# Four spectral transformer layers: the feed-forward half one pipeline step later, and the two output biases added to the rows by GpSimd in place of bias matmuls

## The diff under test

TensorE, ScalarE and VectorE take `hidden`, `gelu`, `out` and `add_gelu` of step p-3 where they took p-2; the second normalization and its transposition stay at p-2. TensorE runs `hidden` ahead of `to_frequencies`, and both ahead of `project`; `out` stands before the second `project_differences`. ScalarE runs `gelu` right after `turned`, ahead of `evict`. The two bias matmuls go; POOL adds each bias to the rows in SBUF, at the end of its body, after the rows have been read by their normalization, and VectorE's two additions wait for that as well. The biases are loaded to all 128 partitions. Four bodies instead of two are unrolled at the start of each layer, and one more at the end of all.

```diff
--- before.py
+++ after.py
@@ -2216,14 +2216,14 @@
     for g in range(-3, 0):
         at(g)
     for layer in range(H1.LAYERS):
-        for c in range(2):
+        for c in range(4):
             at(layer * SEQS + c)
-        with eng.Fori(1, SEQS // 2 - 2) as j:
+        with eng.Fori(2, SEQS // 2 - 2) as j:
             for u in range(2):
                 body(Place(layer, j * 2 + u, u))
         for c in range(SEQS - 4, SEQS):
             at(layer * SEQS + c)
-    for g in range(2):
+    for g in range(3):
         at(H1.STEPS + g)
 
 
@@ -2241,9 +2241,9 @@
 
     t = {"d_ln": sb("ln", [P, LAY, 4]), "d_qkv_w": sb("qkv_w", [P, LAY, 3 * WRAP]),
          "d_qkv_b": sb("qkv_b", [1, LAY, 3 * WRAP]), "d_proj_w": sb("proj_w", [P, LAY, D]),
-         "d_proj_b": sb("proj_b", [1, LAY, D]), "d_fc_w": sb("fc_w", [P, LAY, 4 * D]),
+         "d_proj_b": sb("proj_b", [P, LAY, D]), "d_fc_w": sb("fc_w", [P, LAY, 4 * D]),
          "d_fc_b": sb("fc_b", [1, LAY, 4 * D]), "d_mp_w": sb("mp_w", [P, LAY, HB, D]),
-         "d_mp_b": sb("mp_b", [1, LAY, D]), "hartley": sb("hartley", [P, P]), "filter": sb("filt", [P, SEQ])}
+         "d_mp_b": sb("mp_b", [P, LAY, D]), "hartley": sb("hartley", [P, P]), "filter": sb("filt", [P, SEQ])}
     done = ctx.enter_context(nc.semaphore("spec_loaded"))
 
     def load(sp):
...
@@ -2341,6 +2340,7 @@
         hamilton = signal("hamilton", HAM)
         w_mm, w_ev, z_mm, filtered = (signal(n, 1) for n in ("w_mm", "w_ev", "z_mm", "filtered"))
         y_mm, m_mm, y_add, m_add = (signal(n, 1) for n in ("y_mm", "m_mm", "y_add", "m_add"))
+        proj_biased, mp_biased = signal("proj_biased", 1), signal("mp_biased", 1)
         h_mm, h_ev = signal("h_mm", 2), signal("h_ev", 2)
 
         pool_turns, vector_turns = sem("pool_turns"), sem("vector_turns")
...
@@ -2421,7 +2420,12 @@
 
         @block.gpsimd
         def _(pool):
-            for s in (pow_a, pow_c, diffed):
+            def add_bias(p, b, read, done):
+                pool.wait_ge(read.sem, read.at(p.g, ST))
+                pool.tensor_tensor(two(p), two(p), b[:, p.layer, :].unsqueeze(1).to_broadcast([P, ST, D]),
+                                   ALU.add).then_inc(done.sem, 1)
+
+            for s in (pow_a, pow_c, diffed, proj_biased, mp_biased):
                 s.start(pool)
 
             def differences(p):
@@ -2449,6 +2453,10 @@
                     power(p.on(3), mv_a, mv_a_done, veps_a, less_a, rstd_a, shift_a, pow_a, xn_a_done)
                 if p.on(-1).real():
                     power(p.on(-1), mv_c, mv_c_done, veps_c, less_c, rstd_c, shift_c, pow_c, xn_c_done)
+                if p.real():
+                    add_bias(p, proj_b, xn_a_done, proj_biased)
+                if p.on(-2).real():
+                    add_bias(p.on(-2), mp_b, xn_c_done, mp_biased)
 
             steps_of_all_layers(pool, body)
 
@@ -2486,18 +2494,13 @@
                 pe.wait_ge(filtered.sem, filtered.at(p.g - 1, 1))
                 pe.matmul(ps_w[:, 1, :], hartley[:], wT[:], start=True, stop=True).then_inc(z_mm.sem, 1)
 
-            def bias(b, p):
-                pe.matmul(attn_y, one[0:1, :], b[0:1, p.layer, :].unsqueeze(1).to_broadcast([1, ST, D]),
-                          start=True, stop=False, skip_group_check=True)
-
             def back(p):
                 pe.wait_ge(y_add.sem, y_add.at(p.g - 1, 1))
-                pe.wait_ge(m_add.sem, m_add.at(p.g - 2, 1))
-                bias(proj_b, p)
+                pe.wait_ge(m_add.sem, m_add.at(max(p.g - 3, -2) if isinstance(p.g, int) else p.g - 3, 1))
                 pe.wait_ge(filtered.sem, filtered.at(p.g, 1))
                 for t in range(ST):
-                    end = pe.matmul(attn_y[:, t, :], z[:, t * P:(t + 1) * P], head_proj[:, p.layer, :], start=False,
-                                    stop=(t == ST - 1), skip_group_check=True)
+                    end = pe.matmul(attn_y[:, t, :], z[:, t * P:(t + 1) * P], head_proj[:, p.layer, :], start=True,
+                                    stop=True)
                 end.then_inc(y_mm.sem, 1)
 
             def hidden(p):
@@ -2511,14 +2514,13 @@
                     end.then_inc(h_mm.sem, 1)
 
             def out(p):
-                pe.wait_ge(y_add.sem, y_add.at(min(p.g + 1, H1.STEPS - 1) if isinstance(p.g, int) else p.g + 1, 1))
+                pe.wait_ge(y_add.sem, y_add.at(min(p.g + 2, H1.STEPS - 1) if isinstance(p.g, int) else p.g + 2, 1))
                 pe.wait_ge(m_add.sem, m_add.at(p.g - 1, 1))
-                bias(mp_b, p)
-                for b in range(HB):
-                    pe.wait_ge(h_ev.sem, h_ev.at(p.g, b // 2 + 1))
-                    for t in range(ST):
+                for t in range(ST):
+                    for b in range(HB):
+                        pe.wait_ge(h_ev.sem, h_ev.at(p.g, b // 2 + 1))
                         end = pe.matmul(attn_y[:, t, :], hT[:, b, t * P:(t + 1) * P], mp_w[:, p.layer, b, :],
-                                        start=False, stop=(t == ST - 1 and b == HB - 1), skip_group_check=True)
+                                        start=(b == 0), stop=(b == HB - 1))
                 end.then_inc(m_mm.sem, 1)
 
             def project(p, t):
@@ -2535,28 +2537,27 @@
                           stop=True).then_inc(d_mm.sem, 1)
 
             def body(p):
-                here, ahead, behind = p.real(), p.on(2).real(), p.on(-2).real()
+                here, ahead, behind = p.real(), p.on(2).real(), p.on(-3).real()
                 if p.on(-1).real():
                     back(p.on(-1))
                 if ahead:
                     turn_normal_a(p.on(2))
                 if here:
                     turn(p)
+                if behind:
+                    hidden(p.on(-3))
+                if here:
+                    to_frequencies(p)
                 if ahead:
                     project(p.on(2), 0)
                     project(p.on(2), 1)
-                if here:
-                    to_frequencies(p)
+                    project_differences(p.on(2), 0)
+                if p.on(-2).real():
+                    turn_normal_c(p.on(-2))
                 if behind:
-                    turn_normal_c(p.on(-2))
-                if ahead:
-                    project_differences(p.on(2), 0)
-                if behind:
-                    hidden(p.on(-2))
+                    out(p.on(-3))
                 if ahead:
                     project_differences(p.on(2), 1)
-                if behind:
-                    out(p.on(-2))
 
             steps_of_all_layers(pe, body)
 
@@ -2629,17 +2630,16 @@
                     normal_a(p.on(2))
                 if here:
                     turned(p)
+                if p.on(-3).real():
+                    gelu(p.on(-3))
                 if ahead:
                     evict(p.on(2))
+                    differences(p.on(2), 0)
                 if behind:
                     normal_c(p.on(-2))
                 if ahead:
-                    differences(p.on(2), 0)
                     turns_of(p.on(2))
                     differences(p.on(2), 1)
-                if behind:
-                    gelu(p.on(-2))
-                if ahead:
                     cosines(p.on(2))
 
             steps_of_all_layers(act, body)
@@ -2732,10 +2732,12 @@
 
             def add_attention(p):
                 dve.wait_ge(y_mm.sem, y_mm.at(p.g, 1))
+                dve.wait_ge(proj_biased.sem, proj_biased.at(p.g, 1))
                 dve.tensor_tensor(two(p), attn_y, two(p), ALU.add).then_inc(y_add.sem, 1)
 
             def add_gelu(p):
                 dve.wait_ge(m_mm.sem, m_mm.at(p.g, 1))
+                dve.wait_ge(mp_biased.sem, mp_biased.at(p.g, 1))
                 dve.tensor_tensor(two(p), attn_y, two(p), ALU.add).then_inc(m_add.sem, 1)
 
             def body(p):
@@ -2763,8 +2765,8 @@
                     part_turns(p.on(2))
                 if next_one:
                     components(p.on(1))
-                if p.on(-2).real():
-                    add_gelu(p.on(-2))
+                if p.on(-3).real():
+                    add_gelu(p.on(-3))
                 if next_one:
                     multiply_last(p.on(1))
 
...
```

More of the change, by code:

```diff
@@ L2294, in spectral_layers @@
         x = sb("y", [P, TILES, D])
-        one = sb("one", [1, P])
         less = sb("less", [1, P])
@@ L2354, in _ @@
             def _(dve):
-                dve.memset(one[:], 1.0)
                 dve.memset(less[:], -1.0 / D)
@@ L2998 @@
         "d_proj_w": turned(np_in[e + "aproj_w"], 1, 0, 2),
-        "d_proj_b": np_in[e + "aproj_b"][None].copy(),
+        "d_proj_b": rows(np_in[e + "aproj_b"]),
         "d_fc_w": turned(np_in[e + "fc_w"], 1, 0, 2),
@@ L3002 @@
         "d_mp_w": turned(np_in[e + "mproj_w"].reshape(LAY, H1.HB, P, D), 2, 0, 1, 3),
-        "d_mp_b": np_in[e + "mproj_b"][None].copy(),
+        "d_mp_b": rows(np_in[e + "mproj_b"]),
         "hartley": np.kron(hartley(H1.H), hartley(H1.HD)).astype(f32),
```

## What the kernel has to compute

```python
def _attention(x, aw, ab, pw, pb):
    qkv = (x @ aw + ab).reshape(B, S, H, 3 * HD)
    q, k, v = jnp.split(qkv, 3, axis=-1)
    qk = _hamilton(_to_quaternion(q), _to_quaternion(k))
    qkv_p = _hamilton(qk, _to_quaternion(v))      # x, difference, rolled, cos
    f = jnp.fft.fftn(qkv_p.astype(jnp.complex64), axes=(-3, -2))
    out = jnp.fft.ifftn(f * _spectral_filter(S), axes=(-3, -2)).real
    a = out[..., 0] * (1.0 + 0.1 * _modulation(S))
    return a.reshape(B, S, E) @ pw + pb

def _layer(x, p):
    ln1w, ln1b, aw, ab, pw, pb, ln2w, ln2b, fw, fb, mw, mb = p
    x = x + _attention(_layernorm(x, ln1w, ln1b), aw, ab, pw, pb)
    h = _layernorm(x, ln2w, ln2b)
    h = jax.nn.gelu(h @ fw + fb, approximate=False) @ mw + mb
    return x + h
```

## Where the time went without the edit

| what | value |
|---|---|
| time, median of 3 runs | 3730.17 us (3725.27 to 3736.18) |
| profiled execution | 3742.66 us, its span 3740.9 us |
| busy over the span | PE 2732.8, DVE 2262.5, ACT 1739.0, POOL 1384.7 us |
| busy in 2900 to 3400 us, inside the spectral layers | PE 412.66, DVE 414.62, ACT 354.08, POOL 246.26 us |
| granted TensorE clock there | 0.91 of full speed |
| bias matmuls (L2490) there | PE 29.7 us (x68) for `proj_b`, 22.9 us (x66) for `mp_b` |
| POOL 128x255 subtraction (L2430), mean of 64 | 860 ns |

### Its profile

The page is one execution under the profiler, slowest core; times in us unless marked ns, Lnnn a source line. Parts: engine busy times, 40 slices in busy tenths (PEclk is TensorE's granted clock), DMA queues, the critical chain, the costliest instruction groups (busy, mean ns, idle before and its releaser), DMA issues. The chain is left out here.

```text
span 3740.9 us, 67125 instructions
## 1 busy us (share of the span) xinstructions
PE 2732.8 (73%) x15772; PEld 2046.5 (55%) x15773; DVE 2262.5 (60%) x7419; ACT 1739.0 (46%) x4688; POOL 1384.7 (37%) x1758
## 2 busy tenths in 40 slices
PE   4777777760688454099688888879688888888878
PEld 2555555550687343088555555555366666666655
DVE  4676677763343455144455555546678888888864
ACT  3555555540233111033255555542477767667642
POOL 2222222225100442600066776751345445454421
PEclk7777777775899675599788898888689989889889
DMA  5000000000111111111100000010000000000000
GB/s 163 1 1 1 1 1 1 1 1 34 38 39 40 27 24 6 45 40 40 44 7 6 7 9 6 7 40 0 1 0 1 1 0 1 0 1 1 0 1 23
DMA packets 74229, 61.55 MB, mean 16 GB/s; under 512 B 11620, under 2 KB 66628, under 8 KB 73511
## 3 DMA queue, kind: packets, MB, share of 16 engines
q1 hardware_dynamic: 65448, 42.00, 3.8%
q0 software_dynamic: 8576, 17.58, 1.9%
HBM read 34.70 MB, written 24.84 MB: 16 GB/s over the span
## 5 line engine op out<-in xcount | busy, mean ns | idle before, releaser
L1896 POOL TENSOR_SCALAR grp_e<-grp_e,grp_inverse 128x256 f32<-128x256 f32 (+1 forms) x512 | 381.9, 764 | 153.6 <-DVE grp_inverse L2114 153.1
L2015 ACT ACTIVATE grp_e<-grp_s_all,grp_low 128x256 f32<-128x256 f32 (+1 forms) x512 | 229.3, 449 | 248.9 <-DVE grp_low L2094 245.8
L2094 DVE CUSTOM_DVE_ANT_0 grp_s_all<-grp_ps_s,grp_table 128x256 f32<-128x256 f32 (+1 forms) x512 | 172.8, 355 | 98.8 <-PE grp_ps_s L1947 75.4
L2520 PE MATMUL spec_ps_y<-spec_mp_w,spec_hT 128*128 128x128 f32 x1024 | 145.3, 300 | 114.1 <-ACT spec_hT L2620 114.1
L682 PE MATMUL moe_ps_n<-ident,moe_row 128*128 128x128 f32 x148 | 45.0, 304 | 250.0 <-DMA moe_row<-slots_in 249.6
L749 DVE TENSOR_TENSOR moe_hiddenT<-moe_silu,moe_ps_b 128x512 f32<-128x512 f32 x146 | 100.3, 687 | 203.8 <-PE moe_ps_b L690 195.3
L2430 POOL TENSOR_TENSOR spec_dT<-spec_xT_a 128x255 f32<-128x255 f32 x64 | 55.1, 860 | 426.4 <-ACT spec_xT_a L2584 426.4
L2520 PEld LDWEIGHTS spec_ps_y<-spec_mp_w,spec_hT 128*128 128x128 f32 x1024 | 130.6, 206 | 139.6 <-ACT spec_hT L2620 138.6
L1109 PE MATMUL mix_ps_t<-ident,mix_p_all 128*128 128x128 f32 x384 | 113.9, 356 | 110.7 <-DVE mix_p_all L1377 110.4
L1947 PE MATMUL grp_ps_s<-grp_xT,grp_qT 64*128 64x256 f32 (+1 forms) x1024 | 172.4, 419 | 30.4 <-DVE grp_low L2094 29.6
L1087 PE MATMUL mix_ps_s<-mix_kx,mix_qT 128*128 128x144 f32 (+1 forms) x532 | 184.4, 440 | 9.4 <-ACT mix_qT L1196 8.6
(11 more groups left out here) (368 smaller groups left out, 8216.0 us busy)
## 6 DMA issues: line engine op xcount, KB each, us to landing
moe_row<-slots_in SPq DMA_DIRECT2D x150, 64.0 KB, 1.8
slots_out<-moe_out SPq DMA_DIRECT2D x144, 64.0 KB, 1.6
slots_in<-zeros SPq DMA_DIRECT2D x1, 4800.0 KB, 18.5
moe_w<-in_moe_w SPq DMA_DIRECT2D x2, 2048.0 KB, 10.2
slots_in<-moe_rows_in,moe_slot_now POOLq DMA_INDIRECT x128, 2.2
out<-x SPq DMA_DIRECT2D x1, 2048.0 KB, 8.7
one_found<-slots_out,one_slot_now POOLq DMA_INDIRECT x76
grp_found<-slots_out,grp_slot_now POOLq DMA_INDIRECT x64
```

Source lines behind the costliest of these rows:

```text
L1896: pool.tensor_scalar(e[:, t, h, 0:keys(t)], e[:, t, h, 0:keys(t)], inverse[:, t, h:h + 1], None, ALU.mult).then_inc(shared.sem, 1)
L2015: act.activation(e[:, t, h, 0:keys(t)], s_all[:, h % 4, 0:keys(t)], ACT.Exp, bias=low[:, t, h:h + 1], scale=-1.0, accum_out=total[:, t, h: ...
L2094: dve.tensor_tensor_reduce(s_all[:, h % 4, 0:keys(t)], ps_s[score_bank(t, h // 2, fronted)][h % 2][:, 0:keys(t)], table[:, h, P * t:P * t ...
L2520: end = pe.matmul(attn_y[:, t, :], hT[:, b, t * P:(t + 1) * P], mp_w[:, p.layer, b, :], start=False, stop=(t == ST - 1 and b == HB - 1), s ...
```

## Forecast, written ahead of the run

It took VectorE, waiting 2.1 us per roughly 15 us step for `out`, as the bound, with the feed-forward half as each step's tail. Terms -134 + 51 + 5 = -78 us gave 3652 us, between 3605 and 3710.

## Measured

Run time went down by 0.65%.

| | time, median | ratio to the kernel before | 95% interval |
|---|---|---|---|
| before | 3730.17 us | 1 | |
| after | 3704.33 us (3703.97 to 3713.21) | 0.9935 | 0.9919 to 0.9951 |

The account below looks back on a forecast made before the run.

Parts of the forecast that it names:

- the 78 us that were forecast: Whole kernel: -134 us of wait removed, +51 us of wait back, +5 us for an extra body, sum -78 us.
- What removes the wait: VectorE's wait for `out`: 2.1 us per step, all removed by taking it one step later, at most 134 us.
- What comes back on the path to `whole`: VectorE's wait for `whole`: about 0.4 us, 1.5 us in lower-clock steps, 0.8 us on the mean, 51 us in all.
- the slack of 1.8 us: From the end of `last`, ScalarE ends `whole` after 7.1 us; VectorE asks for it after 8.9 us.
- where the prediction had 2.6: Work put ahead of `project` on the path to `whole`: `hidden` 1.99 us, `to_frequencies` about 0.6 us.
- one fast step of 7.1 us: ScalarE's path from the end of `last` (3100.02) to the end of `whole` (3107.09), the basis of the slack.
- the forecast 0.8: Mean new VectorE wait for `whole` per step, 0.8 us, 51 us in all.
- The failed step: POOL's bias additions: about 1.7 us more per step, fitting its idle time; the bias matmuls' own time is then slack.
- the strongest way to end slower: TensorE idles about 3 us before `turn`; clock falls every step, transposes and `hidden` take 3.4 us longer, 3826 us in all.
- `back` off the path: Between `last` and `turn`: `back` and its bias matmul no longer stand there, an estimated 0.4 us.
- The extra body at the end: One more body at the end of all, an estimated cost of 5 us.

## Looking back

### Why the prediction had the direction and missed the size

**The main cause.** GpSimd's two additions of biases were priced at nothing, and they cost most of what the rest of the change gained. With them alone left out (and the biases with them) the kernel took 3642 us, a ratio of 0.9749 or 94 us, more than the 78 us that were forecast; with them it is 0.9935, 26 us measured. With the shift of the feed-forward half alone, and the biases by matmul as before, it took 3676 us, a ratio of 0.9839 or 60 us. With the bias part alone, without the shift, it took 3707 us, 0.9919 or 30 us. So each part is worth something, but the whole is worth less than the shift alone, and no more than the bias part alone, within their intervals.

**What removes the wait: right.** The prediction said that VectorE waits 2.1 us per step for `out`, the second product of the feed-forward half, and that this wait would go. It went completely.

**What comes back on the path to `whole`: right in kind, too small in size.** `whole` is a buffer that ScalarE writes late in a step and VectorE's `part_turns` reads; the path to it runs from VectorE's `last` through TensorE's `turn`, `to_frequencies` and `project`. The prediction said that TensorE's `hidden` ahead of `project` would use up the slack of 1.8 us in the path to it and bring back a wait of 0.8 us on the mean. In the full change the wait is 1.46 us, against 0.1 before. Read off the timelines, on the mean of 32 to 35 steps (us, from the end of `last`):

| kernel | `turn` begins | `turn` takes | until `project` ends | until `whole` ends | whole path | VectorE ready for it |
|---|---|---|---|---|---|---|
| before | 0.77 | 1.41 | 2.38 | 3.45 | 8.0 | 9.05 |
| shift alone | 0.95 | 1.37 | 4.53 | 3.26 | 10.1 | 9.45 |
| full change | 0.21 | 1.96 | 5.08 | 3.28 | 10.5 | 9.12 |
| full change, four unused matmuls | 0.06 | 1.31 | 4.53 | 3.27 | 9.2 | 8.98 |

`hidden` and `to_frequencies` ahead of the end of `project` cost 2.15 us at the mostly high clock of the shift alone, where the prediction had 2.6. Two other things made the path longer than forecast: it started from one fast step of 7.1 us where the mean before was 8.0, and `turn` and the matmuls up to `project` became 0.6 and 0.55 us slower in the full change than in the shift alone, at a lower clock. With the shift alone the wait is 0.69 us, near the forecast 0.8, but by luck: the path is 10.1 us there, and the wait is that short because VectorE itself comes 0.4 us later than before, mostly through a product that takes 1471 ns instead of 1205 beside a GpSimd subtraction that was there all along.

**The failed step: "POOL gains about 1.7 us per step but has idle time for it; the bias matmuls' own time is then slack".** POOL is GpSimd. It had the time, but its addition slows the VectorE instruction beside it. `part_turns` went from 953 to 1164 ns on the mean and the first subtraction of `components` from 683 to 913 ns, 0.44 us per step or 28 us, right behind the wait for `whole`, where nothing takes it up. With the additions left out both durations are back at 958 and 684 ns. They also cost time through TensorE: a longer VectorE instruction ahead of `add_gelu` delays `back`, which writes the same bank, and so lengthens TensorE's idle piece. With the additions left out that piece was 2.6 us instead of 3.07, and the wait for `whole` fell from 1.46 to 0.89 us without any edit of TensorE's work, another 36 us. In the kernel before, with the bias part alone, the same loss (682 to 1214 ns for one instruction) stands ahead of the wait for `out` and is taken out of that wait. The Trainium skill has this on its page "SBUF — State Buffer", section "SBUF: two separate sides": VectorE and GpSimd hold one pair of ports in turn, for the length of an instruction, and a VectorE instruction with two SBUF inputs waits in full for a GpSimd one that reads SBUF and started first. By that rule the subtraction would end one own duration after POOL's addition; in the trace it ends 0.54 us after it, and it takes 0.68 us alone, so the trace agrees nearly.

**The same step missed the clock.** The bias matmul took 0.69 us per step ahead of `out`. Without it, and with `add_gelu` delayed by the longer VectorE instructions, TensorE stands still 3.07 us in one piece ahead of `back`. Its granted clock in the stretch fell from 0.91 to 0.85, which means that more of it ran at 1.2 GHz and less at 2.4 GHz. The low part comes right behind the idle piece, in `back`, the transposes and `turn`: the median matmul of `turn` went from 275 to 421 ns. The forecast named this as the strongest way to end slower, with steps of 16.5 us; it came about in part only, since `hidden` mostly ran at the high clock again (401 ns on the mean against 380 in the kernel with the unused matmuls). Four unused matmuls in the idle piece held the clock at 0.98 and cut the wait for `whole` from 1.46 to 0.28 us per step, and the kernel took 3650 us, a ratio of 0.9765 or 63 us better than the change. With the bias matmuls back, the idle piece is 1.8 us and the clock 0.94. The Trainium skill describes the same pattern on its page "TensorE: Matmul & The Clock Gate", section "HAM oscillation — how this bites in real kernels", there with a wait for a DMA: a wait between bursts of matmuls drops the clock, so that every burst begins at the low level. The trace agrees, with 0.64 us for the first two ident matmuls of `turn` and 0.39 for the same two of its second half.

**These are two costs and not one.** By the steps of the profiled executions, leaving out only the additions gave 14.61 - 13.65 = 0.96 us, filling only the idle piece 0.95, and both together 1.92, with a step of 12.69 us and no wait for `whole`. By the ratios they gave 69, 63 and 116 us.

**`back` off the path: right.** The prediction gave 0.4 us for `back` and its bias matmul no longer standing between `last` and `turn`. `turn` began 0.77 us after the end of `last` before and 0.21 us after it in the change, 0.56 us sooner; with the bias matmuls back it is 0.95. `back` still begins only behind `add_gelu`, but without the bias matmul it is done as `last` ends.

**The extra body at the end: not seen.** It was put at 5 us. From the last `last` to the end of the span the kernel before needs 3740.9 - 3610.9 = 130.0 us and the changed one 3706.7 - 3578.6 = 128.1.

**The sum with measured terms.** 134 us for the wait that went, 1.36 x 64 = 87 us for the one that came and 28 us for the longer VectorE instructions give -19 us, beside the 26 us measured.

What is not shown: which part of the clock's fall comes from the missing bias matmuls and which from the places where GpSimd's additions fall. Every edit that moves one moves the other a little.

### What to carry to other kernels

Work given to GpSimd isn't free because GpSimd is idle: look at which VectorE instructions will run beside it, and whether a wait stands behind them that takes up their longer duration. Ahead of a wait the same additions were taken up by it and the kernel was 30 us faster; behind one they cost 28 us directly and 69 us in all. When a change takes work or waits out of TensorE, ask where its idle time will collect, since one piece of 3 us right ahead of the burst on the critical path went with a clock of 0.85, where pieces of 1.9 and 0.6 us had gone with 0.91, and filling it gave 63 us. Measure the parts of a combined change apart: here the better half alone was 1% faster than the whole. And compare paths, not waits alone: a wait can be short because the engine that waits was itself held up.

### What the runs showed of the hardware

- A GpSimd addition of 128x256 floats in SBUF and a VectorE instruction with two inputs in SBUF run one behind the other. A VectorE 128x512 subtraction took 683 ns alone and up to 1214 ns beside one. The GpSimd addition took 0.72 us in one place of a step and 1.52 us in another, where it started just behind `part_turns`, which kept its normal 0.96 us there.
- A GpSimd subtraction of 128x255 floats did the same to a VectorE 128x1024 product: 1471 ns on the mean in the kernel with the shift alone, against 1205 ns in the kernel before.
- In the kernels with the shift, TensorE's granted clock was the lower, the longer its idle piece ahead of `back`: 0.85 with 3.07 us, 0.87 with 2.6, 0.94 with 1.8, 0.98 with (40.2 + 14.7) / 37 = 1.5 and 1.00 with (25.8 + 10.5) / 39 = 0.9 us. With an idle piece of 2.5 us ahead of the transposes it was 0.85. The length of the piece isn't all of it: with the bias part alone, 2.6 us ahead of `out` and 0.7 us ahead of `back` went with 0.95.
- Four added matmuls per step that compute nothing made the kernel 1.7% faster (ratio 0.9765 against 0.9935).
